# A first mixture pass in three groups of tokens (1, 3 and 4 chunks) instead of two (2 and 6)

## What was changed

Pass 0 is split into three groups of 1, 3 and 4 chunks, where it had two of 2 and 6. By the formulas above its tiles are 4 + 14 + 25 = 43 instead of 41, so the two passes have 86 instead of 84. The batches in which logits are computed follow the groups. One transposed chunk of the input comes from the host (`TURNED`, the first group's chunks) instead of two. The ring of loaded tiles has 9 buffers instead of 11, and the fills of the sorted buffer for the second and third group share a semaphore. The order tables of all engines and the list of warm matmuls are new.

```diff
-SPLIT = ((2, 6), (3, 2, 3))
+SPLIT = ((1, 3, 4), (3, 2, 3))
...
-BATCH = [range(0, 2), range(2, 5), range(5, 8), range(8, 11), range(11, 13), range(13, 15), range(15, 16)]
+BATCH = [range(0, 1), range(1, 4), range(4, 8), range(8, 11), range(11, 13), range(13, 15), range(15, 16)]
...
 WARM = [
+    ("ty", 86, 512, "tile"),
...
-        NXI, NXH, NX, NW1, NHT, NYT, NXB = 11, 3, 3, 4, 4, 12, 4
+        NXI, NXH, NX, NW1, NHT, NYT, NXB = 9, 3, 3, 4, 4, 12, 4
...
-            return f"fill{g if GP[g] == 0 else GP.index(1)}"
+            return f"fill{min(g, 1) if GP[g] == 0 else 2}"
...
-                            for k in range(g + 1):
-                                POOL.wait_ge(sem(fill_name(k)), filled0(k))
+                            POOL.wait_ge(sem("fill0"), filled0(0))
+                            if g:
+                                POOL.wait_ge(sem("fill1"), sum(filled0(k) for k in range(1, GP.index(1))))
```

The start of TensorE's and the part of GpSimd's order that follows the first 20 scatters (before, all 32 scatters stand ahead of `home.0`):

```diff
     "pe": """
-cen.0 pscore.0 pscore.1 pturn.0 pturn.1 pturn.2 rrank.0 pturn.3 pturn.4 pturn.5 pscore.2 pscore.3 pscore.4 pscore.5 pscore.6 pscore.7 rrank.1 tturn.0
+cen.0 pscore.0 rrank.0 pturn.0 pturn.1 pturn.2 pscore.1 pscore.2 pturn.3 pturn.4 pturn.5 pscore.3 pscore.4 pturn.6 pscore.5 pscore.6 pscore.7 rrank.1
+rrank.2 tturn.0 tturn.1 tup.0 tup.1 tturn.2 tturn.3 tup.2 tdown.0 tdown.1 tdown.2 tturn.4 tup.3 tup.4 tturn.5 tdown.3 tturn.6 tup.5 tdown.4 tup.6
...
     "pool": """
...
+send.20 send.21 send.22 home.0 home.1 home.2 send.23 send.24 home.3 home.4 send.25 home.5 send.26 send.27 home.6 home.7 home.8 home.9 send.28 send.29
+send.30 send.31 home.10 home.11 home.12 home.13 home.14 home.15 home.16 home.17 home.18 home.19 home.20 home.21 home.22 home.23 home.24 home.25 home.26
```

More of the change, by code:

```diff
@@ L102 @@
 WARM = [
+    ("ty", 86, 512, "tile"),
     ("q1", 23, 512, "tile"),
     ("pscore", 21, 512, "tile"),
-    ("q3", 9, 512, "tile"),
-    ("q1", 45, 512, "tile"),
+    ("q3", 8, 512, "tile"),
+    ("q3", 10, 512, "tile"),
+    ("q1", 44, 512, "tile"),
     ("q3", 12, 512, "tile"),
[L108 to L112, removed]
+    ("q3", 14, 512, "tile"),
+    ("q3", 16, 512, "tile"),
     ("issued", 19, 512, "tile"),
@@ L151 @@
     ("rstat", 4, 512, "down"),
+    ("rstat", 5, 512, "down"),
     ("rinv", 2, 512, "down"),
-    ("qrank", 16, 512, "ring"),
+    ("q3", 30, 512, "ring"),
+    ("q3", 32, 512, 50),
     ("issued", 105, 512, 50),
-    ("issued", 106, 512, 50),
+    ("issued", 105, 512, 50),
     ("issued", 106, 512, 50),
@@ L158 @@
     ("issued", 108, 512, 50),
-    ("issued", 109, 512, 50),
+    ("issued", 108, 512, 50),
     ("issued", 109, 512, 50),
     ("issued", 110, 512, 50),
+    ("issued", 111, 512, 50),
     ("issued", 111, 512, 50),
@@ L169 @@
     ("estat", 51, 512, 50),
-    ("enm", 17, 512, 50),
+    ("estat", 54, 512, 50),
 ]
@@ L179 @@
[L179 to L186, removed]
@@ L295 @@
[L295 to L297 removed]
+tload.0 tload.1 tw.0 tw.1 tload.2 tw.2 tw.3 tload.3 tload.4 tload.5 tload.6 tw.4 tw.5 tw.6 tload.7 tw.7 tw.8 tload.8 tload.9 tload.10 tload.11 tw.9
+tw.10 tw.11 tw.12 tload.12 tload.13 tload.14 tw.13 tw.14 tw.15 tload.15 tload.16 tload.17 tw.16 tw.17 tw.18 tload.18 tw.19 tload.19 tload.20 tw.20
@@ new lines @@
+tw.21 tload.21 tload.22 tload.23 tw.22 tload.24 tload.25 tload.26 tw.23 tw.24 tw.25 tw.26 tload.27 tload.28 tw.27 tw.28 tw.29 tload.29 tload.30
+tload.31 tw.30 tload.32 tload.33 yload.0 tw.31 tw.32 yload.1 yload.2 yload.3 tload.34 tload.35 tload.36 tw.33 tw.34 tw.35 tw.36 tload.37 tw.37 tload.38
+tload.39 tload.40 tload.41 tw.38 tw.39 tload.42 tw.40 tw.41 tw.42 yload.4 yload.5 fill.0 yload.6 yload.7 fill.1 fill.2 fill.3 tload.43 tload.44
+tload.45 tload.46 tw.43 fill.4 tw.44 tw.45 tw.46 tload.47 tload.48 tload.49 tload.50 tload.51 tw.47 tw.48 wload.0 tw.49 tw.50 tload.52 fill.5 tload.53
@@ new lines @@
+tload.54 tw.51 tw.52 tw.53 fill.6 tload.55 tload.56 tload.57 tw.54 tw.55 tw.56 tw.57 tload.58 tload.59 tload.60 tw.58 tw.59 tload.61 tw.60 tw.61
+tload.62 tload.63 tload.64 tw.62 tw.63 tw.64 tw.65 tload.65 tload.66 tload.67 tw.66 tw.67 tload.68 tload.69 tw.68 tload.70 tw.69 wload.1 wload.2 tw.70
+tload.71 tload.72 tload.73 tw.71 tload.74 tw.72 tw.73 tw.74 tload.75 tload.76 tw.75 tw.76 tload.77 tload.78 tload.79 tw.77 tw.78 tw.79 yload.8 tload.80
+tload.81 tw.80 tload.82 tload.83 yload.9 tw.81 tw.82 tw.83 tload.84 tload.85 yload.10 yload.11 tw.84 tw.85 yload.12 yload.13 yload.14 yload.15 wload.3
@@ new lines @@
+wload.4 wload.5 eload.0 eload.1 eload.2 eload.3 eload.4 eload.5 wload.6 wload.7 eload.6 wload.8 eload.7 eload.8 wload.9 eload.9 eload.10 wload.10
+wload.11 wload.12 wload.13 wload.14 eload.11 eload.12 eload.13 eload.14 eload.15 wload.15 wload.16 yload.16 yload.17 yload.18 yload.19 yload.20
+yload.21 fill.7 fill.8 yload.22 fill.9 fill.10 store.0 yload.23 store.1 wload.17 wload.18 wload.19 wload.20 wload.21 wload.22 eload.16 eload.17
+eload.18 store.2 store.3 eload.19 store.4 store.5 store.6 store.7 eload.20 eload.21 eload.22 wload.23 wload.24 eload.23 wload.25 wload.26 wload.27
@@ new lines @@
+tdown.11 tturn.14 tup.13 cen.1 tturn.15 tdown.12 tup.14 tturn.16 tdown.13 tup.15 tup.16 tturn.17 tdown.14 tdown.15 tup.17 tturn.18 tdown.16 tup.18
+tturn.19 tdown.17 tturn.20 tup.19 tdown.18 tup.20 tturn.21 tdown.19 tturn.22 tup.21 tturn.23 tup.22 tdown.20 tdown.21 tturn.24 tdown.22 tturn.25 tup.23
+tup.24 tturn.26 tup.25 tdown.23 tdown.24 tup.26 tturn.27 tdown.25 tturn.28 tdown.26 tturn.29 tup.27 tturn.30 tup.28 tdown.27 tup.29 tup.30 tturn.31
+tdown.28 tdown.29 tdown.30 tturn.32 tup.31 tup.32 tdown.31 tturn.33 tturn.34 tup.33 aturn1.0 tturn.35 tdown.32 tup.34 aconv.0 tturn.36 aturn1.1
@@ new lines @@
+tdown.33 aturn1.2 tdown.34 tturn.37 aconv.1 aconv.2 tup.35 tup.36 aturn2.0 tdown.35 tturn.38 aq.0 tup.37 tup.38 tturn.39 tdown.36 tdown.37 tdown.38
+ak.0 tturn.40 tup.39 aturn2.1 tup.40 tturn.41 av.0 aq.1 ak.1 tdown.39 tturn.42 tdown.40 aturn1.3 aturn2.2 aturn3.0 tup.41 aq.2 av.1 av.2 tup.42 ak.2
+tdown.41 tdown.42 aconv.3 aturn4.0 aturn3.1 aturn3.2 aup.0 aup.1 aup.2 aup.3 adown.0 aturn2.3 aq.3 aturn4.1 aturn4.2 ak.3 aup.4 aup.5 aup.6 av.3 aup.7
+aup.8 aup.9 aturn1.4 aturn1.5 aturn3.3 aup.10 aconv.4 adown.1 aconv.5 aturn4.3 aturn2.4 aturn1.6 aup.11 aq.4 aconv.6 adown.2 ak.4 aturn2.5 pturn.7
@@ new lines @@
+pturn.8 pturn.9 aturn1.7 aq.5 ak.5 av.4 av.5 aconv.7 aturn2.6 aturn3.4 pscore.8 aturn3.5 aq.6 pscore.9 pscore.10 aup.12 ak.6 aup.13 aup.14 aup.15
+rrank.3 adown.3 aturn2.7 aq.7 av.6 ak.7 aturn4.4 aturn4.5 aturn3.6 aup.16 aup.17 aup.18 aup.19 aup.20 pturn.10 av.7 adown.4 aturn3.7 aup.21 aup.22
+aup.23 aturn4.6 pturn.11 pscore.11 adown.5 pscore.12 aup.24 aup.25 tturn.43 aturn4.7 aup.26 aup.27 rrank.4 aup.28 aup.29 adown.6 pturn.12 aup.30 aup.31
+tturn.44 pturn.13 tup.43 adown.7 pscore.13 pscore.14 pturn.14 tturn.45 tdown.43 tturn.46 tup.44 tup.45 tturn.47 pscore.15 tup.46 tdown.44 tdown.45
@@ new lines @@
+tturn.48 rrank.5 tup.47 tdown.46 tdown.47 tturn.49 tup.48 tturn.50 tup.49 tturn.51 tup.50 tturn.52 tdown.48 tdown.49 tturn.53 tdown.50 tup.51 tup.52
+tup.53 tturn.54 tdown.51 tdown.52 tdown.53 tturn.55 tup.54 tturn.56 tup.55 tturn.57 tdown.54 tup.56 tdown.55 tturn.58 tup.57 tturn.59 tdown.56 tturn.60
+tup.58 tup.59 tturn.61 tdown.57 tdown.58 tdown.59 tturn.62 tup.60 tup.61 tturn.63 tdown.60 tup.62 tup.63 tturn.64 tdown.61 tdown.62 tdown.63 tup.64
+tturn.65 tturn.66 tup.65 tdown.64 tturn.67 tup.66 tturn.68 tdown.65 tturn.69 tup.67 tup.68 tturn.70 tdown.66 tdown.67 tup.69 tdown.68 tturn.71 tup.70
@@ new lines @@
+tdown.69 tturn.72 tup.71 tturn.73 tdown.70 tup.72 tturn.74 tdown.71 tturn.75 tup.73 tup.74 tturn.76 tdown.72 tdown.73 tup.75 tturn.77 tup.76 tdown.74
+tturn.78 tdown.75 tdown.76 tturn.79 tup.77 tup.78 pturn.15 tdown.77 tturn.80 pscore.16 tup.79 tup.80 tdown.78 tturn.81 tdown.79 tdown.80 qrank.0
+tturn.82 tup.81 tturn.83 pturn.16 pturn.17 pturn.18 tturn.84 tup.82 tdown.81 tturn.85 pscore.17 pscore.18 tup.83 tup.84 tdown.82 tdown.83 pscore.19
+pturn.19 qrank.1 qrank.2 tup.85 tdown.84 tdown.85 warm.0 warm.1 qrank.3 pscore.20 warm.2 qrank.4 warm.3 warm.4 pturn.20 pturn.21 pscore.21 pturn.22
@@ new lines @@
+pscore.22 pscore.23 qrank.5 warm.5 qrank.6 warm.6 qrank.7 warm.7 warm.8 warm.9 warm.10 warm.11 warm.12 warm.13 warm.14 warm.15 warm.16 warm.17 warm.18
+warm.19 warm.20 warm.21 warm.22 warm.23 warm.24 warm.25 warm.26 warm.27 warm.28 warm.29 warm.30 warm.31 warm.32 warm.33 eturn.0 eup.0 eup.1 eup.2 eup.3
+eturn.1 edown.0 eturn.2 eup.4 eup.5 eback.0 eturn.3 eup.6 eup.7 eup.8 eup.9 eup.10 eup.11 eturn.4 edown.1 eturn.5 eback.1 eup.12 eup.13 eup.14 eup.15
+eup.16 edown.2 edown.3 eback.2 eup.17 eup.18 eup.19 eturn.6 eup.20 eup.21 eback.3 eup.22 edown.4 eup.23 eup.24 eback.4 eturn.7 edown.5 eup.25 eup.26
@@ new lines @@
+eup.27 eup.28 eback.5 eup.29 eup.30 eup.31 edown.6 eback.6 eturn.8 edown.7 eturn.9 eup.32 eup.33 eback.7 eup.34 eturn.10 eup.35 eup.36 eup.37 eup.38
```

(73 more changed lines are left out.)

150 lines of the change are left out of this document (23 added, 127 removed).

## What the kernel has to compute

```python
def _L0_ffn_ref(x, wr, br, w1, b1, w2, b2):      # E = 8 experts, H = 128, F = 512
    scores = jnp.einsum('bsh,he->bse', x, wr) + br
    expert_id = jnp.argmax(scores, axis=-1)
    h = jnp.einsum('bsh,ehf->ebsf', x, w1) + b1[:, None, None, :]
    h = jax.nn.gelu(h, approximate=False)
    y = jnp.einsum('ebsf,efh->ebsh', h, w2) + b2[:, None, None, :]
    one_hot = jax.nn.one_hot(expert_id, E, dtype=x.dtype)
    return jnp.einsum('ebsh,bse->bsh', y, one_hot)
...
x = x + 0.5 * _L0_ffn_ref(_layernorm(x), ...)    # pass 0
x = x + _L0_attn_ref(_layernorm(x), ...)
x = x + 0.5 * _L0_ffn_ref(_layernorm(x), ...)    # pass 1
x = x + 0.5 * _L1_ffn_ref(_layernorm(x), ...)
x = x + _L1_attn_ref(_layernorm(x), ...)
x = x + 0.5 * _L1_ffn_ref(_layernorm(x), ...)
```

## Where the time went without the edit

| | before |
|---|---|
| median of 3 runs | 708.43 us (706.48 to 709.72) |
| the profiled execution | 707.32 us, span 705.7 us, mean granted clock 0.947 |
| TensorE busy | 624.3 us (88%) |
| VectorE busy | 449.6 us (64%) |
| ScalarE busy | 328.4 us (47%) |
| GpSimd busy | 367.8 us (52%) |
| chain that ended last | TensorE 49%, GpSimd 17%, VectorE 11%, issue 10%, DMA 8% |

### Its profile

One profiled execution on the slowest core, in us unless ns is written; L12 is line 12 of the kernel. 1 busy time (PEld: TensorE's weight loads), 2 busy tenths in 40 slices (PEclk: granted clock), 3 DMA queues, 4 the chain that ended last, 5 costly groups with the idle time before them and its releaser, 6 DMA issues.

```text
span 705.7 us, 13116 instructions
## 1 busy us (share of the span) xinstructions
PE 624.3 (88%) x3647; PEld 481.3 (68%) x3647; DVE 449.6 (64%) x1882; ACT 328.4 (47%) x1038; POOL 367.8 (52%) x377
## 2 busy tenths in 40 slices
...
GB/s 290 281 183 140 185 225 147 121 51 206 50 1 87 9 68 102 116 208 199 233 199 195 98 60 192 105 114 125 168 232 123 23 57 61 237 53 167 115 85 15
DMA packets 85879, 93.95 MB, mean 133 GB/s; under 512 B 12152, under 2 KB 65307, under 8 KB 85552
## 3 DMA queue, kind: packets, MB, share of 16 engines
...
## 4 chain that ended last, share of the span: by engine, by line
PE 49%; POOL 17%; DVE 11%; issue 10%; DMA 8%; SPq 3%; ACT 2%; DVEq 0%; POOLq 0%; ACTq 0%
POOL xs L1606 11%; PE ps L901 9%; PE ps L894 9%; PE ps L829 5%; PE ps L821 5%; POOL y L1610 5%; PE ps L843 3%; PE ps L736 3%; PE ps L876 3%; PE ps L778 2%; PE ps L884 2%; PE ps L869 2%; PE ps L908 1%; DMA y<-yt,xi 1%; DMA x<-xs 1%
## 5 line engine op out<-in xcount | busy, mean ns | idle before, releaser
L1606 POOL DMA_INDIRECT xs<-X,IDX x128 | 125.4, 980 | 123.7 <-issue 74.1
L1499 ACT ACTIVATE ht<-ps,CL 128x128 f32<-128x128 f32 x336 | 92.5, 381 | 89.5 <-PE ps L821 86.7
L1610 POOL DMA_INDIRECT y<-yt,xi x84 | 83.2, 991 | 66.9 <-DVE yt L1242 53.5
L821 PE MATMUL ps<-xt,w1s 128*128 128x128 f32 x672 | 89.4, 286 | 4.2 <-DVE xt L1236 2.1
L821 PEld LDWEIGHTS ps<-xt,w1s 128*128 128x128 f32 x672 | 83.9, 200 | 6.8 <-DMA w1s<-in_w 2.4
L829 PE MATMUL ps<-W,ht 128*128 (+1 forms) x672 | 86.4, 280 | 2.1 <-ACT ht L1499 1.3
L829 PEld LDWEIGHTS ps<-W,ht 128*128 128x128 f32 x672 | 81.0, 194 | 6.4 <-issue 5.9
L921 PE MATMUL ps<-MT,KC 128*128 128x512 f32 x136 | 66.8, 647 | 5.0 <-DVE sma L1386 4.4
L1597 POOL TENSOR_TENSOR sma<-sma,MH 128x4 f32<-128x4 f32 (+1 forms) x24 | 30.9, 1293 | 45.6 <-DVE sma L951 35.7
L921 PEld LDWEIGHTS ps<-MT,KC 128*128 128x128 f32 x136 | 26.9, 205 | 38.2 <-issue 25.9
L1556 ACT ACTIVATE hb<-ps 128x320 f32<-128x320 f32 x64 | 27.1, 430 | 51.9 <-PE ps L894 51.8
...
## 6 DMA issues: line engine op xcount, KB each, us to landing
...
```

Of the source, the lines that this page charges most:

```text
L821: r = e.matmul(ps[TILE_BANKS[i % n]][:, c * P:(c + 1) * P], W1[i % NW1][:, c * P:(c + 1) * P], XTT[i % NX][:, :], start=True, stop=True)
L1499: r = e.activation(HT[i % NHT][:, c, :], ps[TILE_BANKS[i % len(TILE_BANKS)]][:, c * P:(c + 1) * P], ACT.Gelu, bias=CL[:, bass.ds(r0 * 4 + ...
L1606: return e.indirect_dma_start(dst, bass.IndirectOffsetOnAxis(ap=IDX[:, n:n + 1], axis=0), X[:, n, 0:w], None, bounds_check=hi, oob_is_err= ...
L1610: return e.indirect_dma_start(dst, bass.IndirectOffsetOnAxis(ap=ix, axis=0), src, None, bounds_check=hi_home, oob_is_err=False, engine_sem ...
```

## On the chip

Run time went up by 1.3%.

The changed kernel (called after in what follows, the other one before) takes 715.4 us (median of 21 runs, 711.22 to 721.83); the kernel before, timed beside it, 707.59 us. The ratio is 1.0127 with a 95% interval of 1.0098 to 1.0156. Ratios here are worked out from the executions in the faster of the chip's two states, the medians from all of them, so a ratio can differ by up to 0.3% from that of the two medians beside it.

A forecast was written before the change was run, and what follows sets the result against it. The prediction took the first mixture to be bound by the arrival of tokens, not TensorE. Five tiles more by 80 us, worth 11.5 us, less 4.6 us for two added tiles, gain 7 us: 701 us, range 692 to 711.

The forecast's parts named there:

- two more tiles: Pass 0, where TensorE is full: 43 tiles instead of 41, at 2.3 us of TensorE each, cost 4.6 us.
- splitting the pass in three: First mixture, 20 to 80 us: after 16 scatters 18 tiles instead of 8 can be worked, worth 11.5 us.
- Some 15 tiles at 80 us instead of about 10, worth 11.5 us: TensorE in pass 0: tiles begin near 43 us, five tiles more are done by 80 us, worth 11.5 us.
- a few microseconds: Pass 0: homes between the last scatters start the last group a few microseconds later, which 14 tiles cover.
- TensorE is nearly full behind it, so what is gained moves through: Behind the first mixture's start TensorE is nearly full, so the 7 us gained move through to the end.
- The new order behind it may give or take 2 us: Later stages: their new order may change the time by 2 us either way.
- The way to the other side that was named: First tiles held by DMA of inputs and weights, not scatters: idle time stays, tiles paid, about 713 us; slower given 0.13.

## Review

### Why the prediction was wrong

The forecast was 701 us (692 to 711), faster, with a chance of 0.66. Measured were 715.4 us, a ratio of 1.0127 (1.0098 to 1.0156) to the kernel before.

**The main cause is the ring of loaded tiles, cut from 11 to 9 buffers.** With 11 buffers and all else as in the changed kernel (but for two scratch rings that share their buffers to make the room) the ratio is 1.0027 (0.9999 to 1.0055); 1.0127 / 1.0027 = 1.010 (about 1.006 to 1.014), or 7 us, is what 9 buffers cost. The load of tile i must wait until tile i - 9 has gone home, and homes stand in GpSimd's queue between scatters. With 11 buffers this wait for homes falls from 15.4 to 4.2 us in pass 0 and from 15.2 to 0.5 us in pass 1, and VectorE's wait for loaded tiles from 32.4 to 20.0 us. In the kernel before, with its own order, 9 buffers alone cost 3.7%: 729.95 against 705.6 us. The line `NXI ... = 9` stood in the diff, and the sum of the prediction had no term for it. This omission is the step that failed, and the largest miss. Two more terms were off. As an estimate from the ratios, and if the price of two tiles in the old order holds in the new one:

| term | forecast | measured |
|---|---|---|
| two more tiles | +4.6 us | +7.8 us (1.011) |
| splitting the pass in three | -11.5 us | -6 us (1.0027 / 1.011 = 0.992; the intervals leave -2 to -10) |
| ring of 9 buffers | no term | +7 us (1.010) |
| sum | -7 us | +9 us (1.0127) |

So the split without the shorter ring was not faster than the kernel before either, and the forecast gain of 7 us would have failed with 11 buffers too.

**"Some 15 tiles at 80 us instead of about 10, worth 11.5 us": wrong.** Both kernels have 9 tiles worked by 80 us and 33 by 140 us, and TensorE's idle time up to 140 us is 37.9 us where it was 36.1 us. The prediction counted the tiles that scatters make available and took the delay of the last group for "a few microseconds". It is 20: the last scatter starts at 87.9 instead of 68.0 us. GpSimd does a scatter or a home each 1.28 us, in order, and a home waits for its tile; the ten homes take 12.8 us, their waits 4.5 us, and the first scatter starts 2.9 us later. The second group's extra tiles had to cover this delay. The first result of a tile also came later than before, at 61.1 instead of 52.8 us; TensorE waited 13.9 us for the third group's routing, which stood ahead of the first tiles in its order. The Trainium skill, page GPSIMD Engine Reference, section Key points, says to use GpSimd for indirect DMAs as the only option; in these traces all 128 scatters and all homes are issued by that engine.

**A first scatter sooner was not the answer either.** The small group was meant to start the tiles early, and its first scatter came later than before, at 26.2 instead of 23.3 us. A reordered front, which also works the first two tiles ahead of the third group's routing, starts it at 18.0 us. It gave 1.0163 with 9 buffers and, starting at 19.0 us, 1.0068 with 11, against 1.0127 and 1.0027 without it, and its last scatter stayed at 87.9 and 88.2 us. So it won nothing. The second group's scatters did not move (35.9 instead of 35.7 us), as they now waited 12.9 us for the fills of the sorted buffer.

**"Two more tiles cost 4.6 us": right in kind, rather small in size.** Two tiles more in the kernel before, alone, gave 711.42 against 705.05 us, 1.011 (1.0065 to 1.0155), which is 4.6 to 10.9 us. TensorE's time is the lower end of it.

**"TensorE is nearly full behind it, so what is gained moves through": true for losses.** The two tiles went through to the end, as did the ring's 7 us. The split with 11 buffers got back most of what its two tiles cost. By 140 us it has worked 35 tiles, two more than before, though 38 of 140 us are idle, and less of the attention block; between 140 and 220 us TensorE is busy 78.2 us instead of 74.1 us. The two kernels with the new front and the old order from about 250 us on have these 78.2 us too, and the one with the old front and the new order behind it has 74.1 us. So the gain belongs to the three-group front. Whether it is the split or the new order up to there was not separated.

**"The new order behind it may give or take 2 us": held.** The kernel before with the new order from about 250 us on gave 1.0022 (0.9992 to 1.0052). But an order fits its front: the changed kernel with the old order from there on took 732.8 us with 9 buffers and 719.77 us with 11.

**The way to the other side that was named** (first tiles held by the DMA of inputs, 713 us) came near in time and missed in cause, so the near hit is luck. It was right that the idle time stays and two tiles are paid; but 7 of the 9 us are those of the shorter ring, which it doesn't have. What held the first tiles was routing and the queue of scatters and homes; DMA engines were busy 0.51 of the time between 40 and 60 us, less than the 0.72 before. Only with the reordered front did a transfer hold scatters, the 12.9 us for the fills.
